# Two transformer layers on one core: three loop nests written out, with orders moved across their borders

## The edit

The loops over the batches and over the layer-1 heads are unrolled in the program, on every engine. With that, five orders change:

- Query projections in layer 1 form one stream: head group `h` projects, during its heads 6 and 7, the first two query heads of group `h+1`; at the start of `h > 0` only query head 2 is projected, between the score tiles, and head 0 projects nothing inside its chunks. The scores of head 1 stand ahead of the first transposes.
- Keys and values have semaphores of their own; the scores wait for the keys, the first product with the values waits for the values. The block of latent keys of head 0 is written straight into `k1h`/`k1l`. The staging in `e1` is its second half.
- In layer 0 the copy of the lower sums (`low_out0`) and `fold0` come one slot later on ScalarE, two on VectorE; `nmh` is made by VectorE instead of ScalarE; stores, loads and `scale0` are shifted to match.
- The first two context and weight tiles of the next batch are loaded ahead of the stores of the output.
- GpSimd splits the queries of the next group's first heads before the output weights of this one.

```diff
-                with pe.Fori(0, KV1) as h:
+                for h in range(KV1):
                     def scores1(j, t):
+                        if j == 0 and t < 2:
+                            emptied1(3 * t + 2)
+                        if j == 0 and t == 0:
+                            pe.wait_ge(k1_landed, b * (14 * 16) + (2 + 4 * h) * 16)
...
                     def pv1(j, c):
                         if c == 0:
+                            if j == 0:
+                                pe.wait_ge(v1_landed, (b * KV1 + h + 1) * 64)
+                                emptied1(PVB)
...
-                    q_project(h, 0, list(range(DC)))
-                    pe.wait_ge(kv_landed, b * (KV1 * KVL) + h * KVL + KVL)
-                    pe.wait_ge(acc_evac, b * NACC + h * 8 + (A_WO1 + 1))
-                    scores1(0, 0)
-                    scores1(0, 1)
-                    q_project(h, 1, [0, 1])
-                    scores1(0, 2)
-                    q_project(h, 1, [2, 3])
-                    scores1(0, 3)
-                    q_project(h, 1, [4, 5, 6, 7])
+                    if h == 0:
+                        emptied1(TB1[0])
+                        q_project(h, 0, list(range(DC)))
+                        scores1(0, 0)
+                        emptied1(QB)
+                        q_project(h, 1, [0, 1])
+                        scores1(0, 1)
+                        q_project(h, 1, [2, 3])
+                        scores1(0, 2)
+                        q_project(h, 1, [4, 5, 6, 7])
+                        scores1(0, 3)
+                    else:
+                        scores1(0, 0)
+                        scores1(0, 1)
+                        emptied1(QB)
+                        q_project(h, 2, [0, 1, 2, 3])
+                        scores1(0, 2)
+                        q_project(h, 2, [4, 5, 6, 7])
+                        scores1(0, 3)
...
-                            ahead = 2 if j == 0 and t == 0 else 0
                             for i in range(3):
-                                if i == ahead and j < R1 - 1:
+                                if i == 0 and j < R1 - 1:
                                     scores1(j + 1, t)
...
-                                if c in q_steps[j > 0] and j < R1 - 2:
+                                if c in q_steps[j > 0] and projects(h, j):
                                     q_project(h, j + 2, q_steps[j > 0][c])
```

```diff
 # ScalarE, layer 0
-                        if i == 10 and g + 1 < KV0:
-                            split_max0(g + 1)
                         exp0(g, i // UT, i % UT)
-                        if i == UT - 1 and g > 0:
-                            low_out0(g - 1, R0 - 1)
-                        elif i % UT == UT - 1 and i > UT:
-                            low_out0(g, i // UT - 1)
+                        if i % UT == 0 and g * R0 + i // UT >= 2:
+                            low_out0(*divmod(g * R0 + i // UT - 2, R0))
...
 # VectorE, layer 0
                 def split_max0(g):
+                    v.wait_ge(nm_turned, b * KV0 + g + 1)
+                    v.tensor_copy(nmh, ps[0:R0, item_bank(g, 2 * GT), :]).then_inc(nm_hi, 1)
                     v.wait_ge(nm_hi, b * KV0 + g + 1)
                     lo(nml, ps[0:R0, item_bank(g, 2 * GT), :], nmh).then_inc(mx0_done, 1)
...
-                        if i == UT - 1 and g > 0:
-                            fold0(g - 1, R0 - 1)
-                        elif i % UT == UT - 1 and i > UT:
-                            fold0(g, i // UT - 1)
+                        if i % UT == 1 and g * R0 + i // UT >= 2:
+                            fold0(*divmod(g * R0 + i // UT - 2, R0))
...
 # ScalarE, layer 1: the split of a query tile, three heads ahead
-                                if t == 3 and i == 0 and j < R1 - 3:
+                                if t == 3 and i == 0 and h * R1 + j + 3 < H1:
                                     q_split(head1(b, h, j + 3))
...
 # GpSimd, layer 1
-                    for j in range(R1):
-                        q_split(head1(b, h, j))
+                    for j in range(0 if h == 0 else 3, R1 + 3):
+                        if h * R1 + j < H1:
+                            q_split(head1(b, h, j))
                     for c in range(R1):
                         g_split(G_WO1 + c, h * DC)
...
 # SyncE, end of a batch
+                if b + 1 < B:
+                    wait(p_used, chunk1(b, KV1 - 1, R1 - 1, C1 - 1) + (1 + NUSED))
+                    for c in range(2):
+                        load_g(G_KV0 + c, rows(w_kv0, c, 0, 512), 512, 0, b + 1)
+                        load_ctx(0, c, b + 1)
                 for t in range(TT):
                     wait(acc_evac, b * NACC + (A_BW + 2 * t + 3))
                     sp.dma_start(out[ds(b, 1), t * P:(t + 1) * P].rearrange("a p d -> p (a d)"), x[:, t, :]).then_inc(out_stored, 16)
```

More of the change, by code:

```diff
@@ L241, in block_program @@
         k_packed = [sem(f"k_packed{i}") for i in range(2)]
-        kv_landed = sem("kv_landed")
+        k1_landed = sem("k1_landed")
+        v1_landed = sem("v1_landed")
         m_packed = [sem(f"m_packed{i}") for i in range(2)]
@@ L354, in block_program, with projects @@
         NLN, NFP, NFA, NFD = 5, 6, 4, 11
+        def projects(h, j):
+            return h * R1 + j + 2 < H1 and not (h > 0 and j == 0)
         def wait_bank(eng, b, phase, k, w_last, ph_extra=0, w_extra=0):
@@ L376, in stage @@
             slot = STAGE[i]
+            if i == ST_KV1:
+                return k1h[:, S:S1], k1l[:, S:S1]
             if slot < SLOT_C:
@@ L410, in _, with load_g @@
                 sp.sem_inc(sum0_stored[i], 16)
-            with sp.Fori(0, B) as b:
-                def load_g(w, src, cols=D, extra=0):
-                    wait(g_lo, b * NG + extra + (w + 1))
+            for b in range(B):
+                def load_g(w, src, cols=D, extra=0, of=b):
+                    wait(g_lo, of * NG + extra + (w + 1))
                     sp.dma_start(graw[:, w % 2, 0:cols], src).then_inc(g_landed[w % 2], 16)
@@ L429, in wq1_tile, with load_ctx @@
                     return wq1.rearrange("(c p) n -> p c n", p=P)[:, :, ds(n * P, P)]
-                def load_ctx(pas, c):
+                def load_ctx(pas, c, of=b):
                     if c >= 2:
-                        wait(ctx_lo, b * (2 * DC) + (pas * DC + c - 1))
-                    sp.dma_start(craw[:, c % 2, :], ctxT[ds(b, 1), c * P:(c + 1) * P, :].rearrange("a p s -> p (a s)")).then_inc(ctx_landed[c % 2], 16)
+                        wait(ctx_lo, of * (2 * DC) + (pas * DC + c - 1))
+                    sp.dma_start(craw[:, c % 2, :], ctxT[ds(of, 1), c * P:(c + 1) * P, :].rearrange("a p s -> p (a s)")).then_inc(ctx_landed[c % 2], 16)
                 for c in range(DC):
-                    load_g(G_KV0 + c, rows(w_kv0, c, 0, 512), 512)
-                    load_ctx(0, c)
+                    if b == 0 or c >= 2:
+                        load_g(G_KV0 + c, rows(w_kv0, c, 0, 512), 512)
+                        load_ctx(0, c)
                     if c == 1:
@@ L557, in _ @@
                     next_q(g, 1)
+                    store_sum(g, 0)
                     if g > 0:
                         store_inverses(g - 1)
-                        load_inverses(g - 1)
-                    store_sum(g, 0)
                     if more:
                         pack_max(g + 1)
-                    else:
+                    if g > 0:
+                        load_inverses(g - 1)
+                    if not more:
                         load_g(G_WO0 + 2, rows(wo0, 2))
@@ L605, in load_k1 @@
                     for part, dst in ((0, k1h), (1, k1l)):
-                        sp.dma_start(dst[:, lo:hi].bitcast(F32), k1s[ds(b, 1), part, ds(h, 1), :, lo:hi].rearrange("a h p s -> p (a h s)")).then_inc(kv_landed, 16)
+                        sp.dma_start(dst[:, lo:hi].bitcast(F32), k1s[ds(b, 1), part, ds(h, 1), :, lo:hi].rearrange("a h p s -> p (a h s)")).then_inc(k1_landed, 16)
                 def load_v1(h, lo, hi):
                     for part, dst in ((0, v1h), (1, v1l)):
-                        sp.dma_start(dst[:, lo:hi, :].bitcast(F32), v1s[ds(b, 1), part, lo:hi, :, ds(h * HD1, HD1)].rearrange("a c p n -> p (a c) n")).then_inc(kv_landed, 16)
+                        sp.dma_start(dst[:, lo:hi, :].bitcast(F32), v1s[ds(b, 1), part, lo:hi, :, ds(h * HD1, HD1)].rearrange("a c p n -> p (a c) n")).then_inc(v1_landed, 16)
+                load_q(head1(b, 0, 0), wq1_tile(0))
                 load_g(G_KV1, rows(w_kv1, 0))
@@ L624, in _ @@
                     load_g(G_KV1 + c, rows(w_kv1, c))
-                for i in range(8):
+                load_q(head1(b, 0, 1), wq1_tile(1))
+                for i in range(1, 8):
                     if i < 4:
@@ L629, in _, with load_head, load_wo1 @@
                         store(ST_KV1 + i, A_KV1 + i, v1_dst(0, C0 + i - 4), v1_dst(1, C0 + i - 4))
-                wait(*stored(b, ST_KV1))
-                load_k1(0, S, S1)
```

(97 more changed lines are left out.)

12 lines of the change are left out of this document (3 added, 9 removed).

## What the kernel has to compute

```python
x = x + xattn0(layernorm(x), ctx)   # 32 heads of 32, 8 key/value heads, 1024 keys from ctx
x = x + ffn0(layernorm(x))          # base matrix + top-2 of 8 low-rank experts
x = x + xattn1(layernorm(x), ctx)   # 32 heads of 128, 4 key/value heads, keys = ctx and latents (1536)
x = x + ffn1(layernorm(x))          # top-16 of 64 rank-8 experts
# x: (2, 512, 1024), ctx: (2, 1024, 1024)
```

## Baseline

| | before |
|---|---|
| profiled execution, time | 3783.91 us |
| profiled execution, span | 3782.0 us |
| TensorE busy | 3584.5 us (95%) |
| VectorE / ScalarE / GpSimd busy | 1948.3 / 1767.7 / 1179.2 us |
| first layer-1 head group of batch 0, about 690 to 974 us: TensorE busy | 274.39 us |
| layer 0 of batch 0, 125 to 560 us: TensorE busy | 414.30 us |
| maximum of a layer-1 score tile (L1658), mean | 1757 ns |
| exponential of a layer-1 tile (L1237), mean | 1540 ns |
| low part of one 128x1024 weight tile on GpSimd, layer-1 query (L1308 qwl), mean | 2381 ns |
| granted TensorE clock, mean | 0.986 |

### One profiled run, no edit

How to read it: one execution, slowest core, us unless ns; L and a number is a source line. 1 busy time by engine, 2 the same in 40 slices (tenths; PEclk the granted TensorE clock), 3 DMA queues, 4 the chain that set the end, 5 groups by cost and what they waited for, 6 DMA issues and landing times.

```text
span 3782.0 us, 50720 instructions
## 1 busy us (share of the span) xinstructions
PE 3584.5 (95%) x16896; PEld 2804.7 (74%) x16896; DVE 1948.3 (52%) x2504; ACT 1767.7 (47%) x2487; POOL 1179.2 (31%) x591
## 2 busy tenths in 40 slices
PE   8999999899999999999889999998999999999998
PEld 7666678787787787787676656786877877877876
DVE  5666212455455455455556663124554554554555
ACT  3678522454354454454236785224543544544542
POOL 5688743111111111111256887431111111111112
PEclk9999999999999999999999999999999999999999
DMA  5111334202002002000251113342021020021002
GB/s 176 42 43 29 101 115 137 78 29 68 29 29 67 29 29 67 29 29 28 74 176 44 41 29 101 115 137 78 29 68 29 29 67 29 29 67 29 29 28 73
DMA packets 187100, 231.86 MB, mean 61 GB/s; under 512 B 19728, under 2 KB 128272, under 8 KB 186832
## 3 DMA queue, kind: packets, MB, share of 16 engines
q1 hardware_dynamic: 186832, 228.36, 19.2%
HBM read 181.64 MB, written 33.82 MB: 57 GB/s over the span
## 4 chain that ended last, share of the span: by engine, by line
issue 71%; POOL 27%; PE 1%; POOLq 0%; DVE 0%; ACT 0%; DVEq 0%
POOL pl L1308 10%; POOL gl L1308 9%; POOL qwl L1308 4%; POOL cl L1308 2%; POOL act L1369 0%; PE ps L672 0%; PE ps L673 0%; PE ps L674 0%; POOL x L1395 0%; POOL rstd L1322 0%; POOL vw L1340 0%; POOL kp L1349 0%; POOLq L1311 0%; PE ps L738 0%; POOL vx L1341 0%
## 5 line engine op out<-in xcount | busy, mean ns | idle before, releaser
L1066 ACT ACTIVATE ph<-ps 128x512 fp32r<-128x512 f32 x768 | 457.1, 598 | 811.3 <-PE ps L813 811.3
L1308 POOL TENSOR_TENSOR gl<-graw,gh 128x1024 fp32r<-128x1024 f32 (+1 forms) x204 | 420.7, 2063 | 1177.5 <-ACT gh L1066 1177.5
L1444 DVE TENSOR_TENSOR pl<-ps,ph 128x512 fp32r<-128x512 f32 x768 | 520.9, 685 | 391.3 <-ACT ph L1066 391.3
L1658 DVE TENSOR_REDUCE nmax<-ps 128x1 f32<-128x1536 f32 x256 | 449.8, 1757 | 388.6 <-PE ps L674 388.6
L1308 POOL TENSOR_TENSOR qwl<-qraw,qwh 128x1024 fp32r<-128x1024 f32 x64 | 152.4, 2381 | 1271.6 <-ACT qwh L1066 1271.6
L1066 ACT ACTIVATE gh<-graw 128x1024 fp32r<-128x1024 f32 (+1 forms) x204 | 188.5, 924 | 674.3 <-PE ps L674 632.6
L1308 POOL TENSOR_TENSOR pl<-e,ph 128x1024 fp32r<-128x1024 f32 x192 | 454.2, 2382 | 94.2 <-ACT ph L1150 93.2
L813 PE MATMUL ps<-ident,e 128*128 128x128 f32 x3072 | 457.4, 272 | 5.9 <-ACT e L1237 5.7
L813 PEld LDWEIGHTS ps<-ident,e 128*128 128x128 f32 x3072 | 380.0, 141 | 107.5 <-ACT e L1237 11.2
L1237 ACT ACTIVATE e<-ps,nmax 128x1536 f32<-128x1536 f32 x256 | 394.2, 1540 | 89.6 <-DVE nmax L1658 89.6
L1519 DVE TENSOR_REDUCE half<-ps 128x1 f32<-128x512 f32 x512 | 344.7, 687 | 116.1 <-PE ps L761 113.5
(11 more groups left out here) (179 smaller groups left out, 6477.0 us busy)
## 6 DMA issues: line engine op xcount, KB each, us to landing
graw<-in_wo_dram SPq DMA_DIRECT2D x80, 512.0 KB, 3.3
qraw<-in_wq_dram SPq DMA_DIRECT2D x64, 512.0 KB, 4.1
craw<-in_ctxT_dram SPq DMA_DIRECT2D x32, 512.0 KB, 3.7
graw<-in_w_kv_dram SPq DMA_DIRECT2D x48, 256.0 KB, 2.7
graw<-in_wq_dram SPq DMA_DIRECT2D x16, 512.0 KB, 4.5
qp<-qh SPq DMA_DIRECT2D x128, 64.0 KB, 2.0
graw<-in_wbase_dram SPq DMA_DIRECT2D x16, 512.0 KB, 3.4
graw<-in_w_kv_dram SPq DMA_DIRECT2D x16, 512.0 KB, 3.8
```

The lines of the kernel that those rows point to most:

```text
L1066: return sc.activation(o, i, ACT.Copy, scale=scale)
L1308: return po.tensor_tensor(o, i, h.bitcast(F32), ALU.subtract)
L1444: return v.tensor_tensor(o, i, h.bitcast(F32), ALU.subtract)
L1658: v.tensor_reduce(nmax[:, j % 2, t:t + 1], ps[:, s_bank(j, t):s_bank(j, t) + 3, :].rearrange("p a n -> p (a n)"), X, ALU.max, negate=True) ...
```

## Measured

Change in run time: -1.3%.

The changed kernel takes 3735.38 us (median of 4 runs, 3728.48 to 3737.31) against 3782.61 us for the kernel before: a ratio of 0.9873, 95% interval 0.9855 to 0.9891. The profiled execution (3728.48 us) was the shortest of the four, so the two traces differ by 55 us of span.

A forecast was written before the change was run, and what follows sets the result against it. The prediction took TensorE, busy 95% of the span, as the bound and summed its waits: -8 -12 +22 -9 -10 +6 -7 +4 = -14 us, or 3769 us. It predicted 3767 us, range 3748 to 3786.

The forecast's parts named there:

- the change leaves its work as it is: Whole kernel: TensorE, busy 95% of the span, keeps the same work, so only idle time before it can be won.
- so the sum goes by waits: Whole kernel: the gain is added up from TensorE's waits, -14 us in all.
- Border of the batches: Start of batch 1: loads ahead of stores start TensorE 13 us earlier, 5 us return as a wait: -8 us.
- the first head group: Layer 1, each batch: waits for query weights (8.2 us) and values (7.1 us) go, 1.5 us appears; -12 us over both.
- the stream of query projections: Layer-1 head groups: +22 us at group starts, -9 for query waits, -10 for low parts, +6 for GpSimd's query split.
- the group starts: Start of every layer-1 group: maximum and exponential lie open, 3.5 us where 0.7 us showed; eight times, +22 us.
- the rest: Layer-1 groups: query wait gone in six later groups -9 us, low-part wait filled -10 us, GpSimd's split +6 us.
- the wait for the output weights behind the query split: Layer 1: GpSimd splits a query (2.4 us) ahead of the output weights, 1 us of wait six times: +6 us.
- the wait for the low parts of the exponentials: Layer-1 group ends: new projections fill the low-part wait, about 1.7 us each of the 30.4 us: -10 us.
- The later fold: Layer 0: takes away most of the 9.5 us wait for half maxima, -7 us.
- making nmh (the high part of the score maxima) on VectorE: Layer 0: lengthens VectorE's chain by a pass, 12 times some 0.3 us on the wait for al: +4 us.
- The way to the other side: Output product held back 3 us at six borders, third context tile eats the border gain: about 3789 us; slower 0.10.

The follow-up runs named there:

- the first group alone mended: Loops written out, first head group's first two query tiles loaded early, keys and values on own semaphores, query stream as before: 3741.83 us, 0.9894 of the kernel before.

## Review

### Why the prediction was wrong

The kernel got 47 us faster (3782.6 to 3735.4 us); 14 to 16 us had been forecast, with 3748 us as the lower end. The main cause of the measured gain is a term that the forecast set to nothing: the loops themselves. Written out with every order left as it was, they gave 26.8 us (3780.5 to 3753.8 us). With this term the forecast's own sum would have been 41 us.

- **The step that failed: "the change leaves its work as it is", and "so the sum goes by waits" that the moved orders touch.** The forecast read the diff as moved orders and took the unrolling as free. But in the looped kernel wait counts that depend on a loop variable were computed in registers on the engine's own queue (7,590 such instructions in the trace, none of which the busy times count), and each pass of a loop ended in a branch. Writing out TensorE's loops alone gave 5.2 us, those of the other engines alone 13.6 us, all of them 26.8 us. Three things were seen in its place:
  - Hand-overs inside the layer-1 head groups came earlier: TensorE's waits for layer-1 exponentials fell from 23.1 to 18.4 us. They stayed at 23.0 us with the batch loop alone written out, which leaves the register instructions of a head group as they were; no branch stands between these waits, which points to the register arithmetic and not to the branches.
  - The loader lost 3.8 us at the end of its batch loop, between the last store and the next load; without the loop TensorE's wait for the first context tile fell from 13.9 to 9.7 us.
  - TensorE's granted clock was higher: a mean of 0.990 instead of 0.986 in the two traces, an estimate of half of the 30 us between them and of 4 to 11 us of the 26.8 us. Why it was higher is open in part: four of eight groups kept the full clock behind a wait that was as long as before.

- **Border of the batches: right.** 8 us had been forecast, 13 us of earlier start less 5 us of wait at the third tile. The wait there measured 5.8 us, and the early loads were worth 5.1 us on top of the 4.2 us that the written-out loops take from the same wait.

- **Layer 1: the first head group right, the stream of query projections mis-sized.** The forecast had -12 us for earlier query weights and values at the first group, and +9 us for the stream through the groups (+22 us at the group starts, -13 us from the rest). Measured on top of the loops were -15.0 us in all, -10 to -12 us of it with the first group alone mended, which leaves -3 to -5 us for the stream, within the noise of such a difference. The exposed maximum and exponential came as forecast (waits of 3.5 us at the starts), and so did the wait for the output weights behind the query split (1.75 us of idle, 1 us forecast). The mis-sized term is the wait for the low parts of the exponentials: the forecast let the 2.1 us wait at the first chunk of each group stand and took 10 of 30.4 us away, while 21 us went. In the trace the first score tile of the next head now precedes the transposes, so its maximum, which stands ahead of those low parts in VectorE's queue, runs beside the transposes; these partly run at half clock behind the gap, which hides the wait further. This account is read from one group's timeline and no run isolates it. The price of the group starts was too low as well: with projections put back behind the last score tile and one query split moved, the kernel took 3684.8 us, 50.6 us less, where the forecast had 22 + 6 us for these two.

- **Layer 0: right in direction for each half, both several times too small; that their sum came near (-3 us forecast, +2.6 us measured) is luck.** The later fold was put at -7 us, and making nmh (the high part of the score maxima) on VectorE at +4 us. With nmh left on ScalarE the layer-0 stage of the two batches is 23.7 us shorter than with the loops alone (291.7 to 281.1 and 292.4 to 279.3 us); with it on VectorE only 0.4 to 0.6 us a batch remain. Two things were missing in the sizes. An idle gap costs more than it shows, since a matmul recorded as 0.39 us gives way to the next after 0.23 us and the first one behind a gap holds the next up longer: by these 0.27 us the 38 waits for half maxima, 0.25 us each, cost an estimate of 38 x 0.52 = 20 us, not 9.5 us. And the longer waits for nml, the low part of the maxima (1.84 instead of 0.9 us), brought the granted clock of the stage down from 0.99 to 0.96.

- **The way to the other side did not come.** It had GpSimd's late query split hold the output product back 3 us at six borders and the third context tile eat the gain at the batch border. The first was a wait of 1.75 us each, and the second did not happen: the border stayed 5.1 us better with the third tile's wait in it.

### What to carry to other kernels

Count the instructions of a looped kernel that no busy time shows: on engines that hand over to each other every microsecond, register arithmetic for wait counts and the ends of loops cost more here (27 us) than all the moved orders won (20 us), and writing the loops out with nothing else changed is a run worth making first. Price a wait in front of a pipelined engine as its idle time plus the overlap that the neighbours lose, and look at the granted clock behind it; a change that removes many small waits and makes one longer can end at nothing. When work is moved to fill one wait, look at the place it leaves: here five chunks of projection put back behind the last score tile, with one split moved, gave as much as the whole change.

### What the runs showed of the hardware

- Writing out the loops gave 26.8 us with every order kept: 5.2 us with TensorE's alone and 13.6 us with the other engines' alone; some 8 us more came only with both.
- A loop's branch can be hidden on a queue that runs ahead and bare on another: seven of TensorE's branches took 3.4 to 3.9 us each in the kernel before and left 0.2 us of idle time in all in front of its matmuls, while the loader's branch of 0.05 us at the batch border was followed by 3.5 us without an instruction. With the other engines' loops written out, TensorE stood idle 0.7 to 1.1 us behind its own branch at five group starts.
- The granted clock can fall behind a gap of no more than 1.84 us: it was 0.62 in the 4.5 us behind such a wait in layer 0, with the engine busy throughout. In the same stage it stayed at 1.00 behind all twelve waits of 0.9 us of the kernel with the loops written out and no order changed.

```profile
183.00:186.00 3.00, 1.33 (x6) 0.73 (x4) 2.04 (x4) 3.00 (x4) 2.83 (x3) 1.00 0.03 3
186.20:190.70 4.50, 4.50 (x9) 2.35 (x10) 1.58 (x3) 0.00 (x0) 1.85 (x1) 0.62 0.18 62
```

These are the windows before and behind the wait at 186.17 us, in the kernel with the loops written out and only the new orders of layer 0: TensorE is busy 1.33 of 3 us, then all of 4.5 us, and a mean of 0.62 means that about three quarters of these were at 1.2 instead of 2.4 GHz.
